# Scores, shift and energies in four 32-row tiles of TensorE's array instead of two of 64 rows

### Which function is being tuned?

```python
k, v = (ctx.reshape(B, 77, 16, 8) @ w.T + b for w, b in ((wk, bk), (wv, bv)))
q = _layernorm(x).reshape(B, 128, 16, 8) @ wq.T + bq
energy = jnp.einsum('nqhd,nkhd->nhqk', q, k)
attn = jax.nn.softmax(energy / jnp.sqrt(jnp.float32(D_MODEL)), axis=-1)
x = x + jnp.tanh(g_xattn[0]) * (jnp.einsum('nhqk,nkhd->nqhd', attn, v).reshape(B, 128, 128) @ wo.T + bo)
t = _layernorm(x).reshape(-1, d)
route_prob = jax.nn.softmax(t @ switch_w + switch_b, axis=-1)
# each token goes to its argmax expert e: gelu(t @ w1[e] + b1[e]) @ w2[e] + b2[e], times its route_prob
x = x + jnp.tanh(g_ffn[0]) * out
```

### What does the change do?

The 128 rows fall into four quarters of 32 rows with four heads each, and the scores, the shift and the energies go quarter by quarter in four row tiles. The block-diagonal keys are 308 columns wide instead of 616, and 12 zero columns stand behind them. Eight chunks are as before (64 keys of two heads). Each of the other two holds the tails of two quarters one above the other: 52 rows and 12 rows without a key, twice, each half a product of its own in its row tile with 64 columns of weights. A pass (of scores, and of the shift) is therefore twelve products in three rounds, with a wait for the products of the round before ahead of the second (mains_done) and of the third (tails_done). The chunks are shared out over the three PSUM banks as 3, 3 and 4. The energies are three products of 308 columns in a bank each, a wait for two of them, and two of 154 columns. The diff, cut:

```diff
-    HALF = P // 2
-    HH = H // 2
-    HL = HH * L
+    Q = 4
+    QROWS = P // Q
+    QH = H // Q
+    QL = QH * L
     HV = HD + 1
 
 
     HEAD_ROWS = P // 2
     TAIL_KEYS = L - HEAD_ROWS
     TAIL_HEADS = H // 2
-    TAIL_ROWS = TAIL_HEADS * TAIL_KEYS
+
+    TAIL_PART = QH * TAIL_KEYS
+    TAIL_ROWS = P
+
+    QC = QH * HEAD_ROWS + P // 2
     CA = H // 2
     CH = CA + H // TAIL_HEADS
-    assert 0 < TAIL_ROWS <= P
+    assert 0 < TAIL_PART <= P // 2
...
-    PER_BANK = 512 // L
     E_BANKS = 3
-    assert PER_BANK < HH and 2 * (HH - PER_BANK) * L <= 512
-    T_CHUNKS = [(0, 4), (4, 8), (8, CH)]
+
+    PAIR = QH // 2
+    assert QL + PAIR * L <= 512
+    T_CHUNKS = [(0, 1, 6), (2, 3, 7), (4, 5, 8, 9)]
     T_BANKS = len(T_CHUNKS)
-    assert E_BANKS + T_BANKS == 6 and CA == 8
+    T_START = [sum(len(cs) for cs in T_CHUNKS[:n]) for n in range(T_BANKS)]
+    assert E_BANKS + T_BANKS == 6 and CA == 8 and CH == 10
...
-        def chunk_rows(c):
-
-            return P if c < CA else TAIL_ROWS
-
-        def chunk_keys(c):
-
-            r = c // (CA // 2) if c < CA else c - CA
-            at = c % (CA // 2) * P if c < CA else CA // 2 * P
-            return slice(r * HALF, r * HALF + HALF), slice(at, at + chunk_rows(c))
+        def chunk_keys(c, quarter=None):
+
+            if c < CA:
+                r, at, part = c // 2, c % 2 * P, slice(0, P)
+            else:
+                r, at, part = quarter, Q // 2 * P, slice(quarter % 2 * (P // 2), (quarter % 2 + 1) * (P // 2))
+            return slice(r * QROWS, r * QROWS + QROWS), slice(at, at + part.stop - part.start), part
 
         def chunk_place(c):
 
-            n = [c0 <= c < c1 for c0, c1 in T_CHUNKS].index(True)
-            at = (c - T_CHUNKS[n][0]) * P
-            return bank[3 + n][0:chunk_rows(c), at:at + P]
+            n = [c in cs for cs in T_CHUNKS].index(True)
+            at = T_CHUNKS[n].index(c) * P
+            return bank[3 + n][:, at:at + P]
+
+        def chunk_probs(c):
+
+            n = [c in cs for cs in T_CHUNKS].index(True)
+            at = (T_START[n] + T_CHUNKS[n].index(c)) * P
+            return slice(at, at + P)
...
         def build_keys(pool, b, k):
 
-            src = k_t[:, bass.ds(b, 1), :].broadcast_to([P, HH, L])
-            mask = halfmask[:, :].rearrange("p (h a) -> p h a", a=1).broadcast_to([P, HH, L])
+            src = k_t[:, bass.ds(b, 1), :].broadcast_to([P, QH, L])
+            mask = quartmask[:, :].rearrange("p (h a) -> p h a", a=1).broadcast_to([P, QH, L])
             for part, keys in KEY_PARTS:
-                last = nc.gpsimd.tensor_tensor(k_bd[:, k % 2, part].rearrange("p (h l) -> p h l", h=HH), src[:, :, keys],
+                last = nc.gpsimd.tensor_tensor(k_bd[:, k % 2, part].rearrange("p (h l) -> p h l", h=QH), src[:, :, keys],
                                                mask[:, :, keys], ALU.mult)
...
+            pool.memset(ctx_t[:, :, P:P + TAIL_ROWS].rearrange("p b (u l) -> p b u l", u=2)[:, :, :, TAIL_PART:], 0.0).then_inc(keyless, 1)
+            pool.memset(k_bd[:, :, QL:QC], 0.0).then_inc(keyless, 1)
...
             def exponentials(b, n):
-                c0, c1 = T_CHUNKS[n]
                 act.wait_ge(score_mm, b + 1)
-                rows_used = P if c1 <= CA else TAIL_ROWS
-                act.activation(probs[0:rows_used, b % 2, c0 * P:c1 * P], bank[3 + n][0:rows_used, 0:(c1 - c0) * P], ACT.Exp,
-                               scale=SCALE).then_inc(exp_done, 1)
+                at, size = T_START[n] * P, len(T_CHUNKS[n]) * P
+                act.activation(probs[:, b % 2, at:at + size], bank[3 + n][:, 0:size], ACT.Exp, scale=SCALE).then_inc(exp_done, 1)
...
-                for r, h0, h1, place in ((1, PER_BANK, HH, bank[2][:, (HH - PER_BANK) * L:2 * (HH - PER_BANK) * L]),
-                                         (0, 0, PER_BANK, bank[0][:, 0:PER_BANK * L]),
-                                         (1, 0, PER_BANK, bank[1][:, 0:PER_BANK * L]),
-                                         (0, PER_BANK, HH, bank[2][:, 0:(HH - PER_BANK) * L])):
-                    half = slice(r * HALF, r * HALF + HALF)
-                    if (r, h1) == (0, HH):
-                        pe.wait_ge(third_bank, b + 1)
-                    last = pe.matmul(place, q_tb[half, b, :], k_bdb[half, k % 2, h0 * L:h1 * L],
-                                     start=(h0 == 0 or r == 1), stop=True, skip_group_check=True)
-                    if (r, h1) == (1, HH):
-                        last.then_inc(third_bank, 1)
+                for r in range(Q - 1):
+                    rows32 = slice(r * QROWS, r * QROWS + QROWS)
+                    part = pe.matmul(bank[r][:, 0:QL], q_tb[rows32, b, :], k_bdb[rows32, k % 2, :],
+                                     start=True, stop=True, skip_group_check=True)
+                    if r < 2:
+                        part.then_inc(first_quarters, 1)
+                pe.wait_ge(first_quarters, 2 * (b + 1))
+                rows32 = slice((Q - 1) * QROWS, P)
+                for n in range(2):
+                    last = pe.matmul(bank[n][:, QL:QL + PAIR * L], q_tb[rows32, b, :],
+                                     k_bdb[rows32, k % 2, n * PAIR * L:(n + 1) * PAIR * L],
+                                     start=False, stop=True, skip_group_check=True)
                 last.then_inc(energy_mm, 1)
 
 
-            TURNS = [8, 4, 0, 5, 1, 6, 2, 7, 3, 9]
+            FIRST = ((4, 2), (0, 0), (2, 1), (5, 2), (1, 0), (3, 1))
+            SECOND = ((8, 0), (8, 1), (6, 3))
+            THIRD = ((9, 2), (9, 3), (7, 3))
+
+            def score_pass(n, chunk):
+
+                for c, r in FIRST:
+                    ins = chunk(c, r)
+                    if c in (1, 3, 5):
+                        ins.then_inc(mains_done, 1)
+                pe.wait_ge(mains_done, 3 * (n + 1))
+                for c, r in SECOND:
+                    ins = chunk(c, r)
+                    if c == 8:
+                        ins.then_inc(tails_done, 1)
+                pe.wait_ge(tails_done, 2 * (n + 1))
+                for c, r in THIRD:
+                    last = chunk(c, r)
+                return last
 
             def scores(b, k):
 
-
-                for c in TURNS:
-                    half, cols = chunk_keys(c)
-                    if c == 9:
-                        pe.wait_ge(first_tail, 2 * b + 1)
-                    ins = pe.matmul(chunk_place(c), k_bd[half, k % 2, cols], q_t[half, b, :], start=c in (0, 4, 8), stop=False,
-                                    skip_group_check=True)
-                    if c == 8:
-                        ins.then_inc(first_tail, 1)
+                def chunk(c, r):
+                    quarter, cols, part = chunk_keys(c, r)
+                    return pe.matmul(chunk_place(c)[part, :], k_bd[quarter, k % 2, cols], q_t[quarter, b, :],
+                                     start=c in (0, 2, 4), stop=False, skip_group_check=True)
+
+                score_pass(2 * b, chunk)
 
             def shift_scores(b):
 
-                for c in TURNS:
-                    half, cols = chunk_keys(c)
-                    if c == 9:
-                        pe.wait_ge(first_tail, 2 * b + 2)
-                    last = pe.matmul(chunk_place(c), headsel[half, cols], shift_t[half, :], start=False, stop=True,
+                def chunk(c, r):
+                    quarter, cols, part = chunk_keys(c, r)
+                    return pe.matmul(chunk_place(c)[part, :], headsel[quarter, cols], shift_t[quarter, :], start=False, stop=True,
                                      skip_group_check=True)
-                    if c == 8:
-                        last.then_inc(first_tail, 1)
-                last.then_inc(score_mm, 1)
+
+                score_pass(2 * b + 1, chunk).then_inc(score_mm, 1)
...
             def weigh_values(b, n):
 
                 pe.wait_ge(exp_done, b * T_BANKS + n + 1)
-                for c in range(*T_CHUNKS[n]):
-                    m = chunk_rows(c)
+                for c in T_CHUNKS[n]:
                     h0, h1 = V_AT[c]
                     at, step, times = V_REPEAT[c]
                     size = (h1 - h0) * HV
 
                     place = M1[:, at:at + (times - 1) * step + size] if times == 1 else \
                         bass.AP(M1.tensor, M1.offset + at, [M1.ap[0], [step, times], [1, size]])
-                    values = v_bd[0:m, h0:h1, b:b + 1, :].rearrange("p h b d -> p b h d")
-                    last = pe.matmul(place, probs[0:m, b % 2, c * P:c * P + P],
-                                     values.broadcast_to([m, times, h1 - h0, HV]),
+                    values = v_bd[:, h0:h1, b:b + 1, :].rearrange("p h b d -> p b h d")
+                    last = pe.matmul(place, probs[:, b % 2, chunk_probs(c)],
+                                     values.broadcast_to([P, times, h1 - h0, HV]),
                                      start=(c == 0), stop=(c == CH - 1), skip_group_check=True)
...
```

(83 more changed lines are left out.)

### Where does the old version spend its time?

How to read it: one execution, slowest core, us unless ns; L and a number is a source line. 1 busy time by engine, 2 the same in 40 slices (tenths; PEclk the granted TensorE clock), 3 DMA queues, 4 the chain that set the end, 5 groups by cost and what they waited for, 6 DMA issues and landing times.

```text
span 196.1 us, 4889 instructions
## 1 busy us (share of the span) xinstructions
PE 172.0 (88%) x1530; PEld 145.2 (74%) x1531; DVE 134.8 (69%) x531; ACT 87.2 (44%) x256; POOL 73.2 (37%) x122
## 2 busy tenths in 40 slices
PE   7777985999999999999999992878997999999930
PEld 3556854888888898888889882753687999999920
DVE  4889937467776887778888878252875776767520
ACT  0455564454444555444455440001464656556520
POOL 7453004732211248421573404000253454554550
PEclk9999999999999999999999996555589999999995
DMA  4889939000000001100010101661023533321000
GB/s 133 226 238 305 221 68 363 10 0 3 0 0 3 2 3 54 54 3 0 29 66 21 54 0 56 168 180 57 6 105 82 153 101 101 94 88 58 16 25 0
DMA packets 13236, 15.44 MB, mean 79 GB/s; under 512 B 2109, under 2 KB 9616, under 8 KB 13212
## 3 DMA queue, kind: packets, MB, share of 16 engines
q1 hardware_dynamic: 11708, 11.96, 22.3%
q0 software_dynamic: 1504, 3.17, 4.6%
HBM read 10.90 MB, written 4.68 MB: 79 GB/s over the span
## 4 chain that ended last, share of the span: by engine, by line
PE 78%; DVE 8%; issue 3%; DMA 3%; ACT 2%; POOL 2%; SPq 0%; DVEq 0%; POOLq 0%
PE ps L938 19%; PE ps_t L860 10%; PE ps_t L1047 9%; PE ps_e L1034 5%; PE ps_t L1034 4%; PE ps_t L871 4%; PE ps_e L844 4%; PE ps L887 4%; PE ps_t L947 3%; PE ps L883 2%; PE ps L891 2%; PE ps L924 2%; PE ps L739 2%; PE ps L793 2%; DMA row_table<-rows,slot_int 2%
## 5 line engine op out<-in xcount | busy, mean ns | idle before, releaser
L938 PE MATMUL ps<-v_bd,probs 128*128 128x90 f32 (+2 forms) x320 | 43.2, 283 | 0.4 <-DVE rows L1199 0.4
L938 PEld LDWEIGHTS ps<-v_bd,probs 128*128 128x128 f32 (+1 forms) x320 | 41.1, 203 | 0.8 <-DVE rows L1199 0.7
L387 POOL TENSOR_TENSOR k_bd<-k_t,halfmask 128x512 f32<-128x512 f32 (+1 forms) x32 | 21.9, 709 | 52.8 <-PE ps_t L871 47.6
L675 ACT ACTIVATE probs<-ps_t 128x512 f32<-128x512 f32 (+1 forms) x48 | 23.2, 531 | 20.5 <-PE ps_t L871 20.5
L578 POOL DMA_INDIRECT out_rows<-res,tok x23 | 22.3, 970 | 23.4 <-DVE res L1424 22.2
L537 POOL DMA_INDIRECT row_table<-rows,slot_int x16 | 16.0, 1002 | 33.7 <-DVE slot_int L1286 30.6
L1047 PE MATMUL ps_t<-w_sb,hid 128*128 x184 | 24.6, 277 | 0.7 <-DVE yb L1415 0.5
L860 PE MATMUL ps_t<-q_t,k_bd 64*128 64x128 f32 (+1 forms) x320 | 22.1, 280 | 1.4 <-ACT probs L675 1.4
L1047 PEld LDWEIGHTS ps_t<-w_sb,hid 128*128 128x128 f32 x184 | 22.4, 192 | 1.1 <-issue 1.1
L860 PEld LDWEIGHTS ps_t<-q_t,k_bd 64*128 64x128 f32 (+1 forms) x320 | 18.8, 183 | 2.6 <-ACT probs L675 1.6
L1175 DVE TENSOR_REDUCE shift<-ps_e 128x12 bf16<-128x924 f32 x16 | 17.8, 1111 | 2.6 <-PE ps_e L844 2.6
(11 more groups left out here) (195 smaller groups left out, 295.4 us busy)
## 6 DMA issues: line engine op xcount, KB each, us to landing
ctx_t<-row_table SPq DMA_DIRECT2D x23, 129.0 KB, 3.0
w_sb<-in_L_ffn_w SPq DMA_DIRECT2D x1, 2048.0 KB, 8.4
w_tile<-in_L_ffn_w SPq DMA_DIRECT2D x5, 256.0 KB, 2.9
row_table<-guard SPq DMA_DIRECT2D x1, 1032.0 KB, 11.0
x_sb<-in_x SPq DMA_DIRECT2D x4, 256.0 KB, 4.9
rows<-in_ctx SPq DMA_DIRECT2D x4, 154.0 KB
b_bc<-in_L_ffn_b SPq DMA_DIRECT2D x1, 512.0 KB, 5.8
out_rows<-res,tok POOLq DMA_INDIRECT x23
```

What stands on the lines that cost most here:

```text
L387: last = nc.gpsimd.tensor_tensor(k_bd[:, k % 2, part].rearrange("p (h l) -> p h l", h=HH), src[:, :, keys], mask[:, :, keys], ALU.mult)
L675: act.activation(probs[0:rows_used, b % 2, c0 * P:c1 * P], bank[3 + n][0:rows_used, 0:(c1 - c0) * P], ACT.Exp, scale=SCALE).then_inc(exp_d ...
L938: last = pe.matmul(place, probs[0:m, b % 2, c * P:c * P + P], values.broadcast_to([m, times, h1 - h0, HV]), start=(c == 0), stop=(c == CH ...
```

### What were the times without the change?

| | |
|---|---|
| time, median of 3 runs | 198.38 us (197.95 to 200.59) |
| the profiled execution | 197.8 us, span 196.1 us |
| TensorE busy | 172.0 us (88%) |
| TensorE weight load busy | 145.2 us (74%) |
| VectorE busy | 134.8 us (69%) |
| ScalarE busy | 87.2 us (44%) |
| GpSimd busy | 73.2 us (37%) |
| mean granted TensorE clock | 0.927 |
| share of TensorE in the chain that ended last | 78% |

### Did it help?

The edit cost 51.2% of the run time.

The changed kernel takes 300.87 us (299.89 to 301.77, four runs) against 199.49 us for the kernel before (197.95 to 202.53, four runs): 1.512 times as long, 95% interval 1.503 to 1.521. The forecast was 205.2 us.

The account below looks back on a forecast made before the run. TensorE was taken to bound the attention: scores 0.10 and shift 0.40 us more a sequence, energies unchanged, 0.50 less overlap, 0.43 x 16 = 6.9 us, setup under 0.3. Forecast 205.2 us, range 199.5 to 209.5.

Parts of the forecast that it names:

- The step that failed: Attention: TensorE bounds the kernel, busy 5.70 of 5.70 us a sequence at the full clock; every term is priced from that.
- The price of a wait: Scores and shift: each wait on TensorE's own results taken as 0.18 us, the loader's idle time in the energies.
- The rounds of the scores: Scores: three stages of 4, 2 and 2 instructions per tile, 1.05 us, plus 0.36 for waits: 1.41 us, 0.10 more.
- 1.41 and 0.90 were forecast: Per sequence: scores 1.41 us for 1.31, 0.10 more; shift 0.90 us for 0.50, 0.40 more.
- The energies, for which no change was forecast: Energies: one dependent wait as before and one more short instruction, so no change from 0.47 us.
- That small bf16 products are bound by their issue: Shift: about 50 ns an instruction taken as the issue rate, so 12 x 45 ns + 0.36 = 0.90 us.
- the direction: Whole kernel: slower by over 2% given 0.76, within 2% 0.18, faster by over 2% 0.06.
- more work on TensorE's path: Scores and shift: ten chunks become twelve in three stages with two waits, together 0.50 us more, less a little overlap.
- nothing gained by the narrower keys: Attention: what VectorE, ScalarE and GpSimd save by keys half as wide lies beside the path.
- the remark that faster scores would be stopped by VectorE: Attention: VectorE's chain to the shift copy ends 0.1 us before the shift's products, so little gain where router steps fall in.
- the strongest gain that was named: Rival: four tiles overlap and hide the waits, scores 1.05 and shift 0.40 us, 5.8 us less, 192.6 us; faster by over 2%: 0.06.

### Why was the prediction wrong?

**The main cause of the 101.4 us is TensorE's clock.** It is granted at 1.00 through the attention before (5.7 us a sequence) and at 0.50 after (12.7 us a sequence); (12.7 - 5.7) x 15, for the sequences after the first, is 105 us, about what was measured. Of this some 30 us are what the waits and the new products would cost at full clock (an estimate, worked out below), and the rest, some 70 us, is the clock. What halves it is that TensorE now waits for its own results in the middle of each pass: the kernel before with only the two waits put into each pass of scores and shift, its products in an order in which they show, and nothing else of the change, took 289.1 us against 198.5, at a clock of 0.50. With the 1.5 us in which TensorE stands idle between the first and the second sequence filled by twelve dense products it still lost the clock, and took 289.8 us.

**The step that failed** is that the prediction took the full clock from the kernel before and summed every term at it, never asking whether the changed loop would keep it. The profile before gave reason to ask: its clock row shows a fall to half at the end of the attention, where TensorE's row drops from 9 to 2, and the code runs products that nobody reads (stay_busy, keep_clock) ahead of the attention and in its last steps. The Trainium skill bears on it in "TensorE: Matmul & The Clock Gate", section "A second HAM failure mode: psum-queue depth-cycling": short idle times between groups of products can cost the clock. The trace agrees: idle times of 0.2 to 0.4 us at the loader (the part of TensorE that loads the weights) go with the fall here, at a busy share of TensorE of 97%. It differs in that the page tells of a clock that goes up and down, while here it stayed at 0.50 for 215 us.

**The price of a wait was mis-sized in the scores.** The prediction took 0.18 us, the loader's idle time in the energies; there two other products stand between the one that is waited for and the wait. With the two waits alone, at full clock, the scores take 2.17 us for 1.31, which is 0.43 us a wait. In the shift the 0.18 was about right: 0.92 us for 0.50, 0.21 a wait. The waits alone are then (0.86 + 0.42) x 16, some 20 us at full clock, an estimate from the first sequence; the other 70 us of that kernel's loss are the clock.

**The rounds of the scores were miscounted.** The prediction gave the three rounds of a pass 4, 2 and 2 instructions in a tile, at 131 ns each. The third round has two products of the last quarter, in one tile, so it is 4, 2 and 4: by the prediction's own rates the scores would have been 1.31 + 0.36 = 1.67 us, not 1.41, about 4 us more for the 16 sequences.

**A term was missing: changes of the weights' width.** Going from 64-column back to 128-column weights leaves the loader idle 0.17 us at full clock and 0.33 at half, without a semaphore. With the tails made as wide as the rest the kernel took 286.9 us instead of 300.9, at the same halved clock. The Trainium skill has the rule in "TensorEngine Tiling (Array Packing)", section "Key Properties": changing the tiling mode drains the engine; the trace agrees as far as it shows the loader idle at these changes, by the times just given. With waits and width changes together the first sequence's scores took 2.40 us and its shift 1.15 at full clock, where 1.41 and 0.90 were forecast. The energies, for which no change was forecast, take 0.63 us for 0.47 in a kernel that has them as changed and runs at full clock (the last one below). So even at full clock the change would have cost about (1.09 + 0.65 + 0.16) x 16 = 30 us, an estimate: 230 us, still above the range given.

**That small bf16 products are bound by their issue was wrong,** though it changed nothing in the outcome: with no wait in a pass, twelve shift products in three 32-row tiles took 0.36 us, 30 ns each, where 45 was assumed. Three tiles do run together: in the first scores at full clock, instructions in three tiles start within 14 ns of each other, and the next three 0.11 us later.

**What was right:** the direction, though its main cause was not in the sum; more work on TensorE's path; nothing gained by the narrower keys (GpSimd 7.9 us and ScalarE 4.7 us less busy, for nothing); and the remark that faster scores would be stopped by VectorE. A kernel with twelve products in 32-row tiles, no wait and no change of width, at full clock (a fourth quarter's scores left out, two chunks summed twice), had scores of 1.10 us and a shift of 0.36 for 1.31 and 0.50, and took 197.4 us against 197.7, no difference. The chain of that kernel and its timeline:

```profile
88.84 1.10 PE ps_t L889 x24
...
90.30 0.28 PE ps_e L860 x2
90.58 0.04 issue
90.63 0.30 PE ps_e L867 x2
...
91.35 0.36 PE ps_t L898 x12
```

```profile
91.31 0.23 PEld L898 LDWEIGHTS ps_t<-shift_t,headsel 32*128 32x128 bf16 x12 [0.15 <-DVE shift_t L1357]
...
91.73 0.14 PEld L917 LDWEIGHTS ps<-ident,rows 128*128 128x128 f32 x1 [0.20 <-DVE rows L1234]
```

TensorE saves 0.35 us a sequence in the scores and the shift, gives 0.16 back in the energies (0.28 + 0.04 + 0.30 us for 0.47), and now waits for VectorE's copy of the shift and for its residual. Of the strongest gain that was named, 5.8 us, 0.3 us were seen, which is within the noise; how the rest divides between the energies and VectorE was not separated.

**What is not settled.** The changed kernel itself was not run with its idle time filled once. That it could not hold the clock rests on three things: its clock fell at 33.2 us, in the first sequence's shift and ahead of that idle time; with six dense products a sequence its clock came back to 1.00 again and again and was lost again (307.3 us); and the waits alone do it in the kernel before. 32-row tiles are not needed for the fall: with the same twelve products on 64 rows the clock was 0.50 too (320.7 us). Whether the changes of width alone would halve the clock was not run; without them, with the waits, it was 0.50 (286.9 us). What in the short gaps the clock answers to was not isolated.

### What carries over to other kernels?

Before a change to a TensorE-bound loop is priced in nanoseconds, ask whether it puts gaps into the loop: waits of TensorE on its own results, inside runs of short products, cost this one half the clock on top of their own 0.2 to 0.4 us each. Read the clock row of the page, not the busy share, which was 97% at half speed. If the clock is down, filling the idle time ahead of the loop with dense products once tells a loop that lost it there from a loop that cannot hold it.

### What did the runs show of the hardware?

- One loop, two clocks: the loop of 32-row tiles without waits in a pass took 255.1 us at a clock of 0.50 and 197.4 us at 1.00, told apart by twelve dense products ahead of the second sequence, where TensorE had been idle for 1.5 us. At half clock its pieces took nearly twice as long (scores 2.02 us for 1.10), and it did not win the clock back while the attention lasted.
- The kernel before, with TensorE idle for 8.1 us instead of 1.5, had its clock back 3 us after it resumed, and the pause cost 9.1 us in all.
- Added work can be nearly free at half clock: 90 dense products, which at the half clock's 0.43 us each would be 39 us, cost 6.5 us; with them the clock was at 1.00 for part of the time (mean 0.62 from 100 to 200 us, where it is 0.50 without them).
